# One core, attention between two feed-forward blocks: V kept in SBUF, the first row maxima spread over the V tiles, and the row of maxima stored in four transfers

**Trace summary.** One profiled execution on the slowest core, in us unless ns is written; L12 is line 12 of the kernel. 1 busy time (PEld: TensorE's weight loads), 2 busy tenths in 40 slices (PEclk: granted clock), 3 DMA queues, 4 the chain that ended last, 5 costly groups with the idle time before them and its releaser, 6 DMA issues.

```text
span 1241.4 us, 35485 instructions
## 1 busy us (share of the span) xinstructions
PE 1129.1 (91%) x14019; PEld 704.4 (57%) x14019; DVE 1107.8 (89%) x2074; ACT 1008.7 (81%) x1319; POOL 792.9 (64%) x911
## 2 busy tenths in 40 slices
PE   1579787699999999999999999999999999998766
PEld 0356332166666666666666666666666666667645
DVE  6787667599999999999999999999999999874787
ACT  3344666599999999999999999999999999776733
POOL 4651772057776777667776777677767776893541
PEclk9888999699999999999999999999999999999978
DMA  4000977624050505314050523325051422000000
GB/s 122 1 1 23 347 290 227 173 38 105 9 113 3 112 5 110 82 33 99 15 113 2 113 54 60 75 40 112 2 112 28 87 50 40 3 2 2 2 9 26
DMA packets 68709, 88.11 MB, mean 71 GB/s; under 512 B 42112, under 2 KB 51264, under 8 KB 68544
## 3 DMA queue, kind: packets, MB, share of 16 engines
q1 hardware_dynamic: 68544, 85.84, 28.2%
HBM read 58.36 MB, written 27.33 MB: 69 GB/s over the span
## 4 chain that ended last, share of the span: by engine, by line
PE 78%; DVE 9%; ACT 4%; POOL 4%; DMA 2%; issue 2%; SPq 1%; ACTq 0%; POOLq 0%; DVEq 0%
PE ps L1339 27%; PE ps L1360 20%; PE ps L1290 11%; PE ps L1364 9%; PE ps L1182 3%; POOL arena L517 2%; PE ps L1157 1%; DMA q_lo<-arena 1%; DVE arena L1041 1%; DVE arena L837 1%; PE ps L1426 1%; PE ps L1312 1%; ACT arena L605 1%; DVE arena L871 1%; DVE arena L1002 1%
## 5 line engine op out<-in xcount | busy, mean ns | idle before, releaser
L721 ACT ACTIVATE arena<-ps,shift 128x1024 f32<-128x1024 f32 x512 | 568.9, 1115 | 42.2 <-PE ps L1339 35.2
L1026 DVE TENSOR_TENSOR arena<-arena 128x768 f16<-128x768 f32 (+1 forms) x512 | 583.1, 1141 | 13.3 <-ACT arena L721 13.3
L517 POOL TENSOR_TENSOR arena<-arena 128x256 f16<-128x256 f32 (+1 forms) x512 | 337.5, 660 | 285.9 <-ACT arena L721 285.9
L1360 PEld LDWEIGHTS ps<-arena 128*128 128x128 bf16 x4096 | 358.9, 97 | 113.6 <-issue 78.8
L1339 PE MATMUL ps<-arena 64*128 64x512 f16 x3328 | 404.8, 378 | 0.4 <-DMA arena<-mrow 0.4
L1360 PE MATMUL ps<-arena 128*128 128x129 f16 x4096 | 397.6, 222 | 4.1 <-POOL arena L517 3.3
L1364 PE MATMUL ps<-arena 128*128 128x65 f16 x4096 | 387.7, 193 | 0.3 <-issue 0.3
L1002 DVE CUSTOM_DVE_ANT_0 arena<-ps,arena 128x512 f32<-128x512 f32 x512 | 349.6, 683 | 34.0 <-PE ps L1298 27.1
L1364 PEld LDWEIGHTS ps<-arena 128*128 128x128 f16 x4096 | 362.7, 98 | 0.5 <-issue 0.5
L702 ACT ACTIVATE arena<-ps 128x512 f32<-128x512 f32 x512 | 304.2, 594 | 40.9 <-PE ps L1290 26.8
L1339 PEld LDWEIGHTS ps<-arena 64*128 64x128 f16 x3328 | 161.5, 95 | 168.4 <-issue 3.8
(11 more groups left out here) (139 smaller groups left out, 1036.4 us busy)
## 6 DMA issues: line engine op xcount, KB each, us to landing
arena<-q_hi SPq DMA_DIRECT2D x64, 256.0 KB, 5.2
v_all<-arena SPq DMA_DIRECT2D x16, 516.0 KB, 2.7
arena<-v_all SPq DMA_DIRECT2D x16, 516.0 KB, 10.1
arena<-dk_hi SPq DMA_DIRECT2D x32, 256.0 KB, 4.1
arena<-q_lo SPq DMA_DIRECT2D x32, 256.0 KB, 6.1
arena<-dk_lo SPq DMA_DIRECT2D x32, 256.0 KB, 6.7
q_hi<-arena SPq DMA_DIRECT2D x8, 512.0 KB, 4.2
dk_hi<-arena SPq DMA_DIRECT2D x8, 512.0 KB, 3.7
```

Of the source, the lines that this page charges most:

```text
L517: nc.gpsimd.tensor_tensor(pl[:, r, 0:n], pf[:, r, 0:n], pf[:, r, 0:n].bitcast(BF16)[:, 1::2], ALU.subtract).then_inc(split_p, 1)
L721: nc.scalar.activation(pf[:, s % RING, :].rearrange("p (b c) -> p b c", b=2), ps[:, 2 * (s % 2):2 * (s % 2) + 2, :], ACT.Exp, scale=DK ** ...
L1026: nc.vector.tensor_tensor(pl[:, r, n:2 * QW], pf[:, r, n:2 * QW], pf[:, r, n:2 * QW].bitcast(BF16)[:, 1::2], ALU.subtract).then_inc(split_ ...
L1360: nc.tensor.matmul(o, pf[:, r, cols].bitcast(BF16)[:, 1::2], vt, start=(k == 0 and i == 0 and q % 2 == 0), stop=False, skip_group_check=True)
```

**Starting point.**

| | before |
|---|---|
| device time, median of 3 | 1238.81 us (1238.14 to 1241.41) |
| time of the profiled execution | 1243.19 us |
| its span | 1241.4 us |
| mean granted TensorE clock | 0.968 |
| PE busy | 1129.1 us (91%) |
| DVE busy | 1107.8 us (89%) |
| ACT busy | 1008.7 us (81%) |
| POOL busy | 792.9 us (64%) |
| DMA traffic | 88.11 MB in 68709 packets |

**Reference program.**

```python
x = L0_attn_y
x = x + 0.5 * _L0_ffn_ref(_layernorm(x, axis=-1), w_gate, w_up, w_down)
x = x + _L0_attn_ref(_layernorm(x, axis=-1), Wq, bq, Wk, bk, Wv, bv, Wo, bo)
x = x + 0.5 * _L0_ffn_ref(_layernorm(x, axis=-1), w_gate, w_up, w_down)
...
att = jnp.einsum('bhqd,bhkd->bhqk', q, k) * scale
att = jax.nn.softmax(att, axis=-1)
out = jnp.einsum('bhqk,bhkd->bhqd', att, v)
```

**Modification.**

- V's high and low halves stay in SBUF (all heads, all tokens); the store and the loads of V are gone. An output pair's high and low halves go into the room of the V pair before it, and those of pair 0 into room of their own. Buffers of the projection stage move to other places.
- The products ahead of the loop are 40 instead of 42 (OFF 8 for 10). They are all issued beside the V tiles, two or three to a tile, behind the tile's six matmuls; before, one product followed each three matmuls. Differences and bases alternate between two banks each (6 and 4, 7 and 5) while they run ahead.
- VectorE takes the first maximum of a tile, then the low half of the tile before, then the other maxima.
- The row of maxima is reduced twice side by side, so that one transfer fills both rows of its destination: four transfers for eight.
- The table for exponentials is loaded ahead of the first one.

The diff, without declarations, counts that follow from it, initial fills and the new places of the outputs:

```diff
@@ -38,7 +38,7 @@
 SQ = 32
-OFF = 10
+OFF = 8
 SHIFT = math.log(256.0)
@@ -125,7 +125,8 @@
-        OUT_AREA = T * E
+        PAIR_V = 2 * T * VW
+        OUT_AREA = (PAIRS * PAIR_V + 2 * T * P) // 2
@@ -133,41 +134,48 @@
-        C = area("o", 0)
-        o_hi = C(T * E, F16).rearrange("p (t e) -> p t e", t=T)
-        o_lo = C(T * E, F16).rearrange("p (t e) -> p t e", t=T)
+        C = area("v", 0)
+        v_flat, o_first = C(PAIRS * PAIR_V, F16), C(2 * T * P, F16)
+        va = v_flat.rearrange("p (h t c) -> p h t c", h=H, t=T)
+        assert top["v"] <= OUT_AREA
+
+        def o_pair(c):
+
+            a = o_first if c == 0 else v_flat[:, (c - 1) * PAIR_V:(c - 1) * PAIR_V + 2 * T * P]
+            return a.rearrange("p (h t e) -> p h t e", h=2, t=T)
+
         B = area("proj", 0)
         xn_b = B(T * D)
-        xt_hi, xt_lo = B(N, F16), B(N, F16)
-        w_hi, w_lo = B(3 * E, F16), B(3 * E, F16)
         wf = B(3 * E)
-        bqk = B(2 * PAIRS)
         bv_wide = tiles(B(PAIRS * P), PAIRS)
-        v_st = [B(H * VW + 1, F16)[:, 0:H * VW] for _ in range(4)]
-        assert top["proj"] <= OUT_AREA == top["o"]
+        qf0 = B(N)
+        assert top["proj"] <= OUT_AREA
...
         one = C(P, F16)
-        vs_ = C(2 * T * VW, F16)
-        vs = vs_.rearrange("p (a t c) -> p a t c", a=2, t=T)
-        pf_, pl_ = C(RING * 2 * QW), C(RING * 2 * QW, F16)
+        pl_ = C(RING * 2 * QW, F16)
         oc = C(4 * VW)
...
         rl = [C(QW) for _ in range(2)]
-        junk = C(QW)
+        junk = [C(QW) for _ in range(2)]
+        late = top["att"]
+        pf_ = C(RING * 2 * QW)
         ot_ = C(2 * OB * QW, F16)
...
-        xd_hi, xd_lo = (pf_[:, h * 3 * QW // 2:(h + 1) * 3 * QW // 2].bitcast(F16) for h in range(2))
-        k0f, qf = pf_[:, 3 * QW:4 * QW], [pf_[:, N:2 * N], ot_.bitcast(F32)]
+        w_hi, w_lo = (pf_[:, h * 3 * E // 2:(h + 1) * 3 * E // 2].bitcast(F16) for h in range(2))
+        k0f = pf_[:, 3 * E:3 * E + QW]
+        xt_hi, xt_lo = ot_[:, 0:N], ot_[:, N:2 * N]
+        qf = [qf0, qb.bitcast(F32)]
+        xd_hi, xd_lo = kb[:, 2 * QW:5 * QW], kb[:, 5 * QW:8 * QW]
         s_k = [kb[:, s * QW:(s + 1) * QW] for s in range(2)]
         s_hi = [[a[:, s * N:(s + 1) * N] for a in (pl_, ka)] for s in range(2)]
-        s_lo = [[a[:, s * N:(s + 1) * N] for a in (qa, vs_)] for s in range(2)]
+        s_lo = [[a[:, s * N:(s + 1) * N] for a in (qa, mb)] for s in range(2)]
         pf = pf_.rearrange("p (r c) -> p r c", r=RING)
@@ -263,6 +272,15 @@
             return g - g // PAIRS
+
+        def diff_bank(g):
+            return 4 if g < AHEAD and g % 2 else 6
+
+        def base_bank(g):
+            return 5 if g < AHEAD - 1 and g % 2 else 7
+
+        def tile_pairs(t):
+            return range(t * AHEAD // T, (t + 1) * AHEAD // T)
@@ -317,15 +335,10 @@
-            def load_v(n, a):
-                sp.dma_start(vs[:, a, :, :], v_all[:, :, bass.ds(n, 1), :].rearrange("p t o c -> p t (o c)")
-                             ).then_inc(v_in[a], 16)
-
             def store_mrow(a):
-                for row in (0, DK):
-                    dst = mb[row:row + 1, a, :].rearrange("o (t s p) -> o t s p", t=T, p=SQ)
-                    for s in range(P // SQ):
-                        sp.dma_start(dst[:, :, s, :], mrow[s * SQ:s * SQ + T, a, :]).then_inc(mrow_in[a], 16)
+                dst = mb[0:DK + 1:DK, a, :].rearrange("r (t s p) -> r t s p", t=T, p=SQ)
+                for s in range(P // SQ):
+                    sp.dma_start(dst[:, :, s, :], mrow[s * SQ:(s + 1) * SQ, a, :]).then_inc(mrow_in[a], 16)
@@ -339,25 +352,11 @@
                     sp.wait_ge(qk_out[s][b], DMA_CREDIT + QK_STORES[s] * PAIRS // 2)
-            def store_v(i, s):
-                sp.wait_ge(vlo_done, CREDIT + 4 * i + s + 1)
-                sp.dma_start(v_all[:, bass.ds(4 * i + s, 1), :, :].rearrange("p o h c -> p (o h c)"),
-                             v_st[s]).then_inc(v_out[s], 16)
-
-            for s in range(4):
-                store_v(0, s)
+            load_set(0, 0)
+            load_set(DK, 1)
             sp.wait_ge(pads, 2)
-            load_set(0, 0)
-            for i in range(T // 4 - 1):
-                for s in range(4):
-                    store_v(i + 1, s)
             sp.wait_ge(mrow_done, 1)
             store_mrow(0)
-            for s in range(4):
-                sp.wait_ge(v_out[s], DMA_CREDIT + 16 * T // 4)
-            load_v(0, 0)
-            load_set(DK, 1)
-            load_v(1, 1)
@@ -371,14 +370,10 @@
                 load_set(row, 0)
-                sp.wait_ge(pv, CREDIT + PS * p + HS)
-                load_v(2 * p + 2, 0)
                 sp.wait_ge(mrow_done, 2 * p + 3)
...
                 load_set(row + DK, 1)
-                sp.wait_ge(pv, CREDIT + PS * p + PS)
-                load_v(2 * p + 3, 1)
             sp.wait_ge(mrow_done, H)
@@ -699,15 +695,14 @@
                     act.wait_ge(max_done, g - 1)
-                nc.scalar.activation(rl[g % 2], ps[:, 6, :], ACT.Relu).then_inc(relu_done, 1)
+                nc.scalar.activation(rl[g % 2], ps[:, diff_bank(g), :], ACT.Relu).then_inc(relu_done, 1)
             for t in range(T):
-                s, b = t % 4, t % 2
-                relu(2 * t)
-                relu(2 * t + 1)
+                b = t % 2
+                for g in tile_pairs(t):
+                    relu(g)
                 act.wait_ge(vproj_done, t + 1)
-                act.wait_ge(v_out[s], DMA_CREDIT + 16 * (t // 4))
-                nc.scalar.activation(v_st[s].rearrange("p (h c) -> p h c", h=H)[:, :, DK:2 * DK],
+                nc.scalar.activation(va[:, :, t, DK:2 * DK],
                                      ps[:, 2 * b:2 * b + 2, :].rearrange("p b (h c) -> p (b h) c", c=DK),
@@ -731,13 +726,9 @@
-            relu(MXH)
-            for g in range(MXH + 1, MXH + OFF // 2):
-                relu(g)
+            load_table(2, ACT.Exp)
             for s in range(LEAD):
                 exp(s, 0)
-            for g in range(MXH + OFF // 2, AHEAD):
-                relu(g)
             for p in range(PAIRS):
@@ -998,19 +986,21 @@
                 dve.wait_ge(relu_done, g + 1)
+                if g >= 2:
+                    dve.wait_ge(max_done, g - 1)
                 par, n = g // MXH % 2, g % MXH
-                nc.vector.tensor_tensor_reduce(out=junk, in0=ps[:, 7, :], in1=rl[g % 2], scale=1.0, scalar=LOW,
+                nc.vector.tensor_tensor_reduce(out=junk[g % 2], in0=ps[:, base_bank(g), :], in1=rl[g % 2], scale=1.0, scalar=LOW,
                                                op0=ALU.add, op1=ALU.max, accum_out=mx[:, par, n:n + 1]
...
                 dve.wait_ge(max_done, MXH * (h + 1))
-                if h == 0:
-                    dve.wait_ge(mneg_clear, 1)
                 if h >= 2:
                     dve.wait_ge(mrow_done, h - 1)
-                nc.vector.tensor_reduce(mneg[:, h % 2, 0:T], mx[:, h % 2, :].rearrange("p (q k) -> p q k", k=2),
+                pairs = mx[:, h % 2, :].rearrange("p (q k) -> p q k", k=2)
+                nc.vector.tensor_reduce(mneg[:, h % 2, :].rearrange("p (r t) -> p r t", r=2),
+                                        pairs.unsqueeze(1).broadcast_to([P, 2, T, 2]),
                                         AX.X, ALU.max, negate=True).then_inc(mneg_ready, 1)
@@ -1035,26 +1025,24 @@
             def v_low(t):
-                s, b = t % 4, t % 2
-                v3 = v_st[s].rearrange("p (h c) -> p h c", h=H)
+                b = t % 2
                 dve.wait_ge(vhi_done, t + 1)
-                nc.vector.scalar_tensor_tensor(out=v3[:, :, 0:DK],
+                nc.vector.scalar_tensor_tensor(out=va[:, :, t, 0:DK],
                                                in0=ps[:, 2 * b:2 * b + 2, :].rearrange("p b (h c) -> p (b h) c", c=DK),
-                                               scalar=1.0 / WS, in1=v3[:, :, DK:2 * DK], op0=ALU.mult,
+                                               scalar=1.0 / WS, in1=va[:, :, t, DK:2 * DK], op0=ALU.mult,
                                                op1=ALU.subtract).then_inc(vlo_done, 1)
-            nc.vector.memset(mneg[:, :, :], 0.0).then_inc(mneg_clear, 1)
             for t in range(T):
-                if t:
-                    pair_max(2 * t - 1)
-                    v_low(t - 1)
-                pair_max(2 * t)
-            pair_max(MXH - 1)
-            row_of_max(0)
+                for n, g in enumerate(tile_pairs(t)):
+                    if g < AHEAD - 1:
+                        pair_max(g)
+                    if g == MXH:
+                        turn_row(0)
+                    if n == 0 and t:
+                        v_low(t - 1)
+                    if g == MXH - 1:
+                        row_of_max(0)
             v_low(T - 1)
-            turn_row(0)
-            for g in range(MXH, AHEAD - 1):
-                pair_max(g)
             for s in range(VLEAD):
@@ -1285,17 +1273,21 @@
                     pe.wait_ge(m_in[h % 2], M_LOADS * (h // 2 + 1))
```

(80 more changed lines are left out.)

**Predicted.** Attention was taken as bound by TensorE; removing 17 us behind V is given back inside V by 4.4 us tiles. With 0.4 us for one more step: 1239.3 us; +5 for half clock: 1244 us, range 1233 to 1258.

**Effect.** The edit cost 1.0% of the run time.

| | before | after |
|---|---|---|
| device time, median of 11 | 1240.22 us (1238.14 to 1241.41) | 1252.25 us (1245.41 to 1259.04) |
| ratio to before, 95% interval | | 1.010, [1.0079, 1.0122] |
| profiled execution: time, span | 1243.19, 1241.4 us | 1254.42, 1252.6 us |
| mean granted TensorE clock | 0.968 | 0.965 |
| DMA traffic | 88.11 MB | 71.19 MB |

The account below looks back on a forecast made before the run.

Parts of the forecast that it names:

- its term for the clock: V stage: TensorE, working about 1.9 us in 4.4, runs three or four tiles at half clock, about 1.5 us more each: +5 us.
- A tile's ring costs 4.4 us instead of 3.1: V stage: first product follows all six matmuls, low half of the tile before follows its maximum; cycle 4.4 us, before 3.1.
- V would end near 245.5 us: End of V stage: fourteen cycles after the first low half at about 182.4 give 244; last low half ends near 245.5.
- About 17 us behind V are removed: Between V and the loop: 6.6 us without scores (row stores), then half-clock scores and last products, until 245.7, are removed.
- The first scores take 1.7 us at full clock: Start of attention: sixteen scores take 1.7 us at full clock; the loop's second step begins near 251.5, as before.
- One more step with maxima adds 0.4 us to the loop: Attention loop: one more step with maxima adds 0.4 us, giving 1239.3 us before the half-clock tiles.
- V in SBUF takes only transfers from beside the path: Attention: bound by TensorE, so keeping V in SBUF only takes transfers out from beside it; no time given.
- The way in which the prediction said that it could come out faster: V stage: Relu and low half overlap the next tile's matmuls, 3.7 us a tile, 1234 us; chance of faster 0.22.

**Why the prediction was right.**

The prediction was 1244 us, slower, with 1233 to 1258; measured are 1252.25 us against 1240.22. The direction and both causes were right, and one of the two was sized too small. The direction was right with some luck: without its term for the clock the prediction's sum was 1239.3 us, no slower than the kernel before, and that term had no row behind its size. The wide range covers the error of 8 us.

The main cause is the order of work in the V stage. There the low half of tile t-1 waits behind the first maximum of tile t on VectorE, that maximum waits for a Relu, the Relu for a difference, and the difference stands behind all six matmuls of tile t on TensorE; the matmuls of tile t+1 wait for that low half, because it frees their two banks. The kernel before passed through three matmuls and no Relu in the same ring. With the low half put ahead of that maximum, and nothing else changed, the kernel takes 1220.7 us instead of 1252.3.

- *A tile's ring costs 4.4 us instead of 3.1.* Right: 4.45 us in the trace at full clock. It was 4.45 too when one difference of each tile was issued six times, which kept TensorE at full clock, whether the tile held two products or three. The double banks did not shorten it.
- *V would end near 245.5 us if the clock held*, 69.7 after its start. Near: 71.8 us with the clock kept by the repeated matmuls, 1.1 of which those matmuls add in the first tile. That it ended at 245.3 there is in part chance, for V began 2.2 us earlier in that execution than in the changed kernel's.
- *About 17 us behind V are removed.* The kind is right, the amount near: from the last low half to the same point of the loop it was 23.0 us and became 8.0, so 15.0. The prediction puts the first 6.6 us down to the row stores; five products filled the same stretch up to 0.4 us before the stores had landed, and both had to go.
- *The first scores take 1.7 us at full clock.* Wrong: TensorE idles for 4.2 us while the last low halves are made, and the sixteen scores took 3.6 us at half clock, with and without the repeated matmuls in the tiles. That is 1.9 us more.
- *TensorE, busy 1.9 us in 4.4, would fall to half clock in three or four tiles, +5 us.* The mechanism is right and this term was mis-sized. The granted clock averaged 0.75 in the stage, half clock touched eleven of 14 tiles, and a tile took 5.3 us on average. With five more matmuls of TensorE work a tile, put where it waited, the clock stayed at 0.99 and the kernel took 1243.9 us, 8.4 less. In the two profiled executions the 14 tiles differ by 12.2 us (74.5 and 62.3), where the prediction had 5. A tile at half clock costs 5.9 us, as estimated. The expectation of three or four such tiles had no row behind it. The Trainium skill, page "TensorE: Matmul & The Clock Gate", section "A second HAM failure mode: psum-queue depth-cycling", tells of a kernel that idles briefly between groups of matmuls often enough for the clock to swing between its two levels. Read so, the stage would lose time in tile after tile, and not in three or four. The trace agrees, with windows of 5 us at 0.95, 0.71, 0.97 and 0.50 in a row.
- *One more step with maxima adds 0.4 us to the loop.* Not seen: the loop took 876.2 us before and 876.1 after.
- *V in SBUF takes only transfers from beside the path.* Right for the loop, and a little more elsewhere: with the old order of products, V in SBUF, four transfers and 40 products ahead instead of 42 the kernel takes 1232.0 us, 8.3 below the kernel before. By the profiled executions 0.8 us of these are in V itself, where a tile no longer waits for a store of V, 1.9 between V and the first scores, and 1.5 from there to the loop. The rest lies ahead of V (1.2) and behind the loop (3.1), and nothing ties it to the change.

In sum: the new order costs 20.3 us against the kernel with the old one, 1232.0 us. Keeping the clock up gives 8.4 of it back, and 11.9 stay with the ring and what follows it. The other parts of the change save 8.3 us against the kernel before, and 12.0 remain.

The way in which the prediction said that it could come out faster, the low half and the Relu running beside the next tile's matmuls, is what the moved low half brings about: 3.09 us a tile, where the prediction had 3.7. So the change is worth 19.5 us against the kernel before once that one call stands in the right place.

**What to carry to other kernels.**

Before products are packed beside other work, write down for each engine the order of its queue and follow the ring across engines: what an in-order queue puts between a result and the instruction that frees its buffer counts in full, and second buffers for things outside the ring don't shorten it. The release of a buffer that the busiest producer waits for goes first in its engine's queue. A longer ring can be paid twice, because TensorE idles in it and its clock may fall: read the granted clock of the stage beside its length.

**What the runs showed of the hardware.**

TensorE fell to 1.2 GHz although its longest waits between the V tiles were 2.44 us. The granted clock of the stage was 0.75 in the changed kernel, and 0.99 in the kernel before, with the low half first, and with one difference of each tile issued six times, which left the tile at 4.45 us and only filled the wait. So useless matmuls in a wait made the kernel 8.4 us faster, though removing the wait was worth 31.5.
